# Ternary weights and u turned by transposing DMAs, chunk 0 turned on TensorE, and a reordered start in a fused token block

### What is the reference?

```python
def _L0_attn_ref(x, Wf, Wi, Wh):
    log_f = jax.nn.log_sigmoid(jnp.einsum('btd,ed->bte', x, Wf))
    log_i = jax.nn.log_sigmoid(jnp.einsum('btd,ed->bte', x, Wi))
    log_tilde_h = log_g(jnp.einsum('btd,ed->bte', x, Wh))
    ...
    log_h0_plus_b_star = jax.lax.associative_scan(jnp.logaddexp, log_values - a_star, axis=1)
    return jnp.exp(a_star + log_h0_plus_b_star)[:, 1:]

def _bitlinear(x, w_latent):
    scale = jnp.clip(jnp.mean(jnp.abs(w_latent), axis=1, keepdims=True), 1e-05, None)
    tern = jnp.clip(jnp.round(w_latent / scale), -1.0, 1.0)
    return x @ (tern * scale).T

def _L0_ffn_ref(x, fast_b, w_fc, w_proj, u, v, gate):
    h = _bitlinear(x, w_fc) + gate * (x @ v.T @ fast_b.T @ u.T)
    r = jnp.maximum(h, 0.0)
    return _bitlinear(r * r, w_proj)

h = nan_to_num(take(embed_table, ids))
h = h + _L0_attn_ref(_layernorm(h), Wf, Wi, Wh)
out = h + _L0_ffn_ref(_layernorm(h), fast_b, w_fc, w_proj, u, v, gate)
```

### Which lines change?

- The ids of chunk 0 are loaded in a layout of their own, so that its gather starts from them directly; the gather signals tile by tile, and VectorE bounds and measures tiles 0 and 1, then 2, then 3.
- Chunk 0's normalised rows (before the gates, and again before fc) are turned by TensorE in float32 and split into high and low parts from PSUM; the transposing DMA does so from chunk 1 on. Hidden states of chunks 0 and 1 are turned whole on TensorE, with no pass through DRAM.
- fc (scaled on ScalarE first), u and proj are turned by transposing DMAs; the TensorE transposes and the ScalarE copies of them are gone. u_parts is float16 and made by two instructions.
- Steps 0, 1 and 2 have orders of their own. Chunk 1's transposes are issued before anything else of the queue's steps; chunk 2 is normalised ahead of the clips of chunk 0; the hidden states of chunk 0 are turned within the gates of chunk 1; in step 2 the projection of chunk 0 comes after all six gate products.
- From step 3 on ScalarE evicts cand_sig, cand_lin, inp, forget in this order (before: forget, inp, cand_sig, cand_lin), and VectorE scans ahead of scaling and emitting an older chunk's output; scan(1) comes ahead of the guard.

```diff
+            sp.dma_start(ids0_sb[:, :], ids.rearrange("b (h p) -> p (b h)", p=P)[:, 0:TILES],
+                         allow_slow_non_contiguous=True).then_inc(ids0_in, 16)
             sp.dma_start(ids_sb[:, :], ids.rearrange("b (h p) -> (b h) p", p=P)).then_inc(ids_in, 16)
...
-            turn_rows(0, 0, 0)
+            def turn_fc(half):
+
+                g = slice(4 * half, 4 * half + 4)
+                sp.wait_ge(fc_scaled, 4 * half + 4)
+                sp.dma_start_transpose(fc_t[:, g, :, :].rearrange("p g k f -> p (g k) f"),
+                                       fc_b[:, g, :].rearrange("p g d -> p (g d)")).then_inc(fc_landed[half], 16)
+
+            def turn_u():
+                sp.wait_ge(u_split, 2)
+                sp.dma_start_transpose(low_u[:, :].rearrange("p (g f) -> p g f", g=FC),
+                                       u_parts[:, :, :, :, :].rearrange("p g a b r -> p (g a b r)")).then_inc(u_landed, 16)
+
+            def turn_proj(k):
+
+                sp.wait_ge(pj_ready, k + 1)
+                sp.dma_start_transpose(proj_t[:, :, k * P:(k + 1) * P], pj_c[:, k, :]).then_inc(pj_landed, 16)
...
+                if isinstance(n, int) and n == 0:
+                    turn_rows(0, 1, 1)
+                    turn_fc(0)
+                    turn_u()
+                    turn_fc(1)
+                    return
+                if isinstance(n, int) and n == 1:
+                    sp.wait_ge(gate_done, 6)
+                    turn_rows(0, 2, 0)
+                    for k in range(KD):
+                        turn_proj(k)
+                    return
+                sp.wait_ge(fc_done, FC * (n - 1))
+                pass_on(sp, sp_passed, n)
+                turn_rows(1, n - 1, 0)
                 if known_below(n, N):
...
-            def gather(c, par):
-
-                for j in range(TILES):
+            def gather(c, par, tiles=range(TILES)):
+
+                for j in tiles:
+                    landed = gathered_first[j] if isinstance(c, int) and c == 0 else gathered[par]
                     pool.indirect_dma_start(
                         rows_raw[:, par, j, :], None, table,
                         bass.IndirectOffsetOnAxis(ap=idx_now[:, par, j:j + 1], axis=0),
-                        bounds_check=V - 1, oob_is_err=False).then_inc(gathered[par], 16)
+                        bounds_check=V - 1, oob_is_err=False).then_inc(landed, 16)
 
...
+            pool.wait_ge(idx0_ready, 1)
+            pool.wait_ge(raw_cleared, 1)
+            gather(0, 0)
+            pool.wait_ge(consts_ready, 3)
+            pool.wait_ge(a_summed, 1)
+            pool.tensor_tensor(a_norm[:, :], a_ss[:, :], plus_half[:, :], ALU.pow).then_inc(a_rooted, 1)
             pool.wait_ge(idx_ready, 1)
-            for c in range(3):
-                if c == 2:
-                    root(0, 0)
-                    clear(2, 0)
-                fetch_index(c, c % 2)
-                gather(c, c % 2)
+            fetch_index(1, 1)
+            gather(1, 1)
+            root(0, 0)
+            clear(2, 0)
+            fetch_index(2, 0)
+            gather(2, 0, (0, 1))
+            root(0, 1)
+            gather(2, 0, (2, 3))
...
+                if start:
+                    clear(3, 1)
+                    fetch_index(3, 1)
+                    gather(3, 1)
+                    root(1, 0)
+                    return
+                if first:
+                    root(0, 2)
+                    clear(4, 0)
+                    fetch_index(4, 0)
+                    gather(4, 0)
+                    return
...
+            sum_fc(range(3))
             for b in range(3):
                 act.wait_ge(w_turned, b + 1)
                 act.activation(w_hi[:, :, :, :].rearrange("p k g e -> p (k g e)")[:, b * 512:(b + 1) * 512],
                                bank[b][:, :], ACT.Copy).then_inc(w_hi_ready, 1)
-
-            act.wait_ge(pj_in, 16)
-            for k in range(KD):
-                act.activation(pj_a[:, k, :], pj_raw[:, k, :], ACT.Abs, accum_out=pj_s[:, 0, k:k + 1])\
-                    .then_inc(abs_summed, 1)
+            sum_fc(range(3, FC))
...
-                wait(act, x_lo_ready[k], c)
+                if isinstance(c, int) and c == 1:
+                    act.wait_ge(cols_turned[k], TILES)
...
+            def cols_high(k):
+
+                for q in range(2):
+                    act.wait_ge(cols_turned[k], 2 * q + 2)
+                    act.activation(x_part(k, 0, 0)[:, 2 * q:2 * q + 2, :, :], turned_cols(q), ACT.Copy)\
+                        .then_inc(cols_hi[k], 1)
+
+            def scale_fc(half):
+
+                act.wait_ge(fc_ready, 4 * half + 4)
+                act.wait_ge(u_scaled, 1)
+                for g in range(4 * half, 4 * half + 4):
+                    act.activation(fc_b[:, g, :], fc_b[:, g, :], ACT.Copy, scale=u_inv[:, g:g + 1]).then_inc(fc_scaled, 1)
+
             normalise(0, 0, h0[:, 0, :, :])
-            x_high(0, 0)
+            cols_high(0)
...
+                def evict_low():
                     evict(n, 0, 2, cand_sig, ACT.Sigmoid)
                     evict(n, 0, 3, cand_lin, ACT.Identity, 0.5)
-                    if known_below(n, N - 1) and not first:
+                    evict(n, 0, 1, inp, ACT.Sigmoid)
+                    evict(n, 0, 0, forget, ACT.Sigmoid)
+
+                if start:
+                    evict(0, 0, 0, forget, ACT.Sigmoid)
+                    evict(0, 0, 1, inp, ACT.Sigmoid)
+                    normalise(0, 1, h0[:, 1, :, :])
+                    x_high(0, 1)
+                    evict(0, 0, 2, cand_sig, ACT.Sigmoid)
+                    evict(0, 0, 3, cand_lin, ACT.Identity, 0.5)
+                    evict(0, 1, 0, forget, ACT.Sigmoid)
+                    evict(0, 1, 1, inp, ACT.Sigmoid)
+                    evict(0, 1, 2, cand_sig, ACT.Sigmoid)
+                    evict(0, 1, 3, cand_lin, ACT.Identity, 0.5)
+                    scale_fc(0)
+                    act.wait_ge(pj_in, 16)
+                    for k in range(KD):
+                        act.activation(pj_a[:, k, :], pj_raw[:, k, :], ACT.Abs, accum_out=pj_s[:, 0, k:k + 1])\
+                            .then_inc(abs_summed, 1)
+                    return
+                if first:
+                    evict_low()
+                    evict(1, 1, 0, forget, ACT.Sigmoid)
+                    evict(1, 1, 1, inp, ACT.Sigmoid)
+                    normalise(1, 0, h1[:, 0, :, :])
+                    cols_high(1)
+                    scale_fc(1)
+                    evict(1, 1, 2, cand_sig, ACT.Sigmoid)
+                    evict(1, 1, 3, cand_lin, ACT.Identity, 0.5)
+                    low_high(0)
+                    normalise(0, 2, h0[:, 0, :, :])
+                    x_high(0, 2)
+                    back(1)
+                    return
+                if second:
...
+            low_rank_product()
+            pe.wait_ge(w_scaled, 6)
...
+            turn_low_rank()
+
+            def turn_normed(k):
+
+                for j in range(TILES):
+                    pe.wait_ge(normed_ready[k], j + 1)
+                    for d in range(KD):
+                        ins = pe.transpose(turned_rows[:, j, d * P:(d + 1) * P], normed[k][:, j, d * P:(d + 1) * P],
+                                           ident[:, :])
+                    ins.then_inc(cols_turned[k], 1)
+
+            turn_normed(0)
...
+            def low_rank(n, m, front):
+                if isinstance(n, int) and n == 1:
+                    pe.wait_ge(cols_lo[1], 2)
+                    pe.wait_ge(low_a_ready, 1)
                 else:
-                    pe.wait_ge(pj_copied, b - 1)
-                for f in range(2):
-                    for k in range(KD):
-                        ins = pe.transpose(y_ps[:, 2 * (b % 2) + f, k * P:(k + 1) * P],
-                                           pj_raw[:, k, (2 * b + f) * P:(2 * b + f + 1) * P], ident[:, :])
-                ins.then_inc(pj_turned, 1)
-
-            def low_rank(n, m, front):
-                pe.wait_ge(x_landed[1], 32 * (m + 1))
-                if isinstance(n, int) and n == 1:
-                    pe.wait_ge(low_a_ready, 1)
+                    pe.wait_ge(x_landed[1], 32 * m)
                 if front:
-                    pe.wait_ge(gate_taken, 8 * n + 1)
+                    pe.wait_ge(gate_taken, 8 * n + 4)
...
+            def turn_hidden(c, parts):
+
+                pe.wait_ge(scanned, 4 * (c + 1))
+                wait(pe, h1_ready, c)
+                for j in range(TILES):
+                    for e in parts:
+                        ins = pe.transpose(turned_rows[:, j, e * P:(e + 1) * P],
+                                           hid[:, e, j * P:(j + 1) * P], ident[:, :])
+                ins.then_inc(hid_turned, 1)
...
-                    pe.wait_ge(x_landed[0], 32 * (n + 1))
+                    if start:
+                        pe.wait_ge(cols_lo[0], 2)
+                        pe.wait_ge(w_lo_ready, 3)
+                    else:
```

(203 more changed lines are left out.)

336 lines of the change are left out of this document (113 added, 223 removed).

### Where does the old version spend its time?

One profiled execution on the slowest core, in us unless ns is written; L12 is line 12 of the kernel. 1 busy time (PEld: TensorE's weight loads), 2 busy tenths in 40 slices (PEclk: granted clock), 3 DMA queues, 4 the chain that ended last, 5 costly groups with the idle time before them and its releaser, 6 DMA issues.

```text
span 963.6 us, 17439 instructions
## 1 busy us (share of the span) xinstructions
PE 896.2 (93%) x5185; PEld 510.2 (53%) x5185; DVE 747.0 (78%) x1314; ACT 785.1 (81%) x1159; POOL 430.5 (45%) x459
## 2 busy tenths in 40 slices
PE   1566999999999999999999999999999999999976
PEld 1233555554555555555555555555555555555544
DVE  6667788787788887877788878878888787888653
ACT  3437789888888898888888988888889888888765
POOL 6532455444455544444555444445554544433120
PEclk9979999999999999999999999999999999999999
DMA  4222243324322333333233333332333333322320
GB/s 138 45 54 50 48 85 81 88 72 94 92 60 76 87 79 80 82 92 93 59 77 85 79 81 80 93 92 61 76 88 77 81 81 92 93 60 69 82 76 22
DMA packets 232410, 74.69 MB, mean 78 GB/s; under 512 B 206918, under 2 KB 226960, under 8 KB 232384
## 3 DMA queue, kind: packets, MB, share of 16 engines
q1 hardware_dynamic: 226240, 70.16, 30.2%
q0 software_dynamic: 6144, 4.21, 2.0%
HBM read 28.20 MB, written 25.17 MB: 55 GB/s over the span
## 4 chain that ended last, share of the span: by engine, by line
DMA 19%; DVE 19%; issue 15%; PE 13%; ACT 12%; SPq 10%; POOL 9%; ACTq 1%; DVEq 0%; POOLq 0%
DMA hid_rows<-spill 11%; SPq L290 9%; DMA spill<-hid_blocks 6%; POOL rstd L353 5%; PE bank L679 5%; ACT normed L418 5%; PE y_ps L653 4%; DVE stats L805 4%; DVE hid L1011 4%; POOL minus_mean L350 3%; PE bank L723 3%; DVE hid_blocks L1018 2%; DVE cand L992 2%; DVE h L1077 2%; ACT cand_lin L456 2%
## 5 line engine op out<-in xcount | busy, mean ns | idle before, releaser
L723 PE MATMUL bank<-x_cols,fc_t 128*128 128x512 f16 x1024 | 265.6, 382 | 0.7 <-issue 0.7
L679 PE MATMUL bank<-x_cols,w_hi 128*128 128x512 f16 x768 | 232.1, 384 | 32.6 <-DMA x_cols<-x_rows 30.8
L348 POOL TENSOR_SCALAR var_eps<-moments 128x4 f32<-128x4 f32 x64 | 61.3, 959 | 414.0 <-DVE moments L809 413.9
L679 PE MATMUL bank<-x_cols,w_lo 128*128 128x512 f16 x768 | 231.1, 383 | 0.0
L653 PE MATMUL y_ps<-proj_t,sq_hi 128*128 128x256 bf16 x1024 | 225.5, 273 | 3.7 <-DVE sq_lo L956 3.5
L653 PE MATMUL y_ps<-proj_t,sq_lo 128*128 128x256 bf16 x1024 | 225.5, 273 | 0.0
L338 POOL DMA_INDIRECT rows_raw<-table,idx_now x128 | 154.0, 1203 | 59.5 <-issue 31.0
L465 ACT ACTIVATE relu<-bank,relu_scale 128x512 f32<-128x512 f32 x256 | 165.5, 687 | 14.0 <-PE bank L727 14.0
L418 ACT ACTIVATE normed<-h,shift,rstd 128x256 f32<-128x256 f32 x256 | 132.7, 596 | 44.2 <-POOL shift L356 44.1
L723 PEld LDWEIGHTS bank<-x_cols,fc_t 128*128 128x128 bf16 x1024 | 100.7, 98 | 115.4 <-issue 3.8
L956 DVE TENSOR_TENSOR sq_lo<-sq,sq_hi 128x1024 f16<-128x1024 f32 x128 | 150.3, 1214 | 11.2 <-ACT sq L478 11.1
(11 more groups left out here) (133 smaller groups left out, 938.1 us busy)
## 6 DMA issues: line engine op xcount, KB each, us to landing
out<-out_sb SPq DMA_DIRECT2D x32, 512.0 KB, 3.0
spill<-hid_blocks SPq DMA_DIRECT2D x32, 256.0 KB, 2.0
hid_rows<-spill SPq DMA_DIRECT2D x128, 64.0 KB
rows_raw<-table,idx_now POOLq DMA_INDIRECT x128, 2.7
x_cols<-x_rows SPq DMA_TRANSPOSE x128, 2.8
sq<-w_fc SPq DMA_DIRECT2D x1, 1024.0 KB, 7.3
pj_raw<-w_proj SPq DMA_DIRECT2D x1, 1024.0 KB, 9.5
w_raw<-wf SPq DMA_DIRECT2D x1, 256.0 KB, 2.9
```

Source lines behind the costliest of these rows:

```text
L679: ins = pe.matmul(bank[gate_bank[p]][:, :], w[:, k, q, :], x_part(0, par, part)[:, :, k, :], start=(k == 0 and w is w_hi and part == 0), s ...
L723: pe.matmul(dst[:, :], fc_t[:, k, f * P:(f + 1) * P], x_part(1, 0, part)[:, :, k, :], start=(k == 0 and part == 0), stop=False)
```

### How fast was the old version?

| what | value |
|---|---|
| time, median of 3 runs (lowest to highest) | 964.39 us (963.3 to 968.18) |
| the profiled execution: its own time, its span | 965.65 us, 963.6 us |
| busy: TensorE, its weight loads | 896.2 us (93%), 510.2 us (53%) |
| busy: VectorE, ScalarE, GpSimd | 747.0 us (78%), 785.1 us (81%), 430.5 us (45%) |
| mean granted clock of TensorE | 0.987 |

### What happened to the run time?

Faster: a run takes 3.4% less time than it did.

The changed kernel takes 933.62 us (933.05 to 934.38, 4 runs) against 965.43 us of the kernel before on the same chips (963.3 to 968.18): a ratio of 0.9663, 95% interval 0.9639 to 0.9687. The profiled execution has a span of 931.4 us, 32.2 us less than before.

The account below looks back on a forecast made before the run. TensorE was taken to bound the steady part, so only the start could gain: chunk 2's gates 23 us sooner, less 2 us for step 2, gave 964.4 - 21 = 943.4 us; predicted 943.5 us, range 934 to 955.

Parts of the forecast that it names:

- the first one: In the steady part, TensorE bounds the kernel, so the new eviction and scan order there was given nothing.
- 2 us had been taken off: In step 2, a deduction of 2 us from the 23 us gain, for waits in its reordered work.
- one window of 30 us: In the steady part, TensorE 29.99 of 30 us busy at full clock, read as TensorE being the bound.
- one lump of 32 us: Chunk 1's to chunk 2's gates: 32 instead of 40 us, without weight turning, the 4.37 us wait and half the slow stretch.
- The three waits named: At the start: chunk 0's gates 6 us sooner, chunk 1's 14 us (the 6 included), chunk 2's 23 us in all.
- the 3.83 us: Before chunk 1's gates: their transposes are issued behind the fetch of hid_rows, 3.83 us after its last issue.

### Why the direction and the start were right and the size was not

**The forecast was 943.5 us with a range of 934 to 955 us; measured were 933.62 us.** The step that failed is the first one: that TensorE bounds the loop (step 3 on), so that the new eviction and scan order gains nothing there. It gained 8.0 us in the traces, the largest part of a miss of 11.2 us (32.2 us between the spans, 21 forecast). The rest is small: 1.3 us more in the start, 1.2 us in step 2, the unrolled step with chunk 2's gates (0.8 us lost where 2 us had been taken off), and 0.7 us at the end.

**What gained in the loop.** Before, a step lasted 27.57 us in the mean, not the 27.28 us that TensorE's work needs. A recurrence ran around TensorE: normalise, evict, candidate and value, scan, spill, fetch of hid_rows, residual, moments, shift, normalise; one turn of it, looked at in the trace, was 27.86 us long (185.17 to 213.03 us). The transposes of the next chunk's rows are issued behind the fetch in the same queue, so TensorE felt it as a wait for x_cols. The change starts the scan 2.7 us sooner in the step: the 1.2 us of scaling an older output stand behind it now, and the candidate's evictions come first. With ScalarE's old order of evictions and VectorE's old order (scaling ahead of the scan) both put back from step 3 on and all else kept, the kernel took 942.17 us, against 933.62 us; a step lasted 27.66 us although the start was as fast as the new one. With only VectorE's old order it took 935.85 us, with only ScalarE's 933.62 us: either new order nearly suffices. With only ScalarE's old order every step lasted 27.28 us, so the second new order had nothing left to gain; with only VectorE's old order the mean was 27.40 us, most of it one wait of 1.89 us early in the loop.

**Why the profile was misread.** The forecast took one window of 30 us with 29.99 us busy as the whole loop. That window lies ahead of the loop's first visible wait; from 200 to 900 us the trace has nine waits of 0.2 to 1.1 us before gate products, 4.6 us in all. And busy time hides a part of each: at the step of 27.94 us the trace shows 0.49 us idle, but the step is 0.66 us over 27.28; at that of 28.53 us it shows 1.08 us idle for 1.25. So 0.17 us of each wait count as busy, since the record of a matmul reaches into the next one: two gate products are shown as 0.60 us long, but the next begins 0.44 us after their start (207.38 and 207.82 us). Waits shorter than this show nowhere, and so the nine make only 6.1 us (4.6 + 9 x 0.17) of the 8.0. The page before had a plainer sign: of the chain of waits that ended last, TensorE was 13%, DMA and VectorE 19% each; in the changed kernel TensorE is 91% of it. The distance from one step's first gate product to the next shows all of it: 28 x 0.287 = 8.0 us.

**An operation that nobody waits for can stand in the way.** A scan with its inputs ready at 192.4 us started at 193.42 us, behind the 1.21 us of scaling an older output, which nobody waited for yet. The Trainium skill states this in "PSUM — Partial Sum Buffer", section "Engine vs sequencer instructions": the ScalarE, VectorE and GpSimd queues are "strict FIFO". The trace agrees, with those 1.21 us.

**The start was right.** Forecast were chunk 0's gates at 25 us, chunk 1's at 41 us and chunk 2's at 73 us; measured were 24.95, 40.70 and 71.61 us, against 30.79, 55.47 and 95.87 us before. That is 24.3 us of the 32.2 us between the two spans, forecast as 23. The last leg, from chunk 1's gates to chunk 2's, was one lump of 32 us for several causes; it measured 30.9 us, and no run splits it, so its nearness does not show that each of these causes was sized rightly. The three waits named did shrink: chunk 0's columns no longer pass the transposing DMA, chunk 1's transposes are issued from 34.44 us instead of 50.59 us, where they stood behind the fetch of the hidden rows, and the wait of 4.37 us before chunk 2's gates is gone. (Before, they were issued 1.3 us after the fetch's last issue at 49.33 us; the 3.83 us that the forecast puts there are the time from that issue until the rows had landed.) TensorE's granted clock was 0.50 from 50 to 60 us before, which is 1.2 GHz; TensorE had idled 3.84 us until 47.94 us and then another 6.41 us until 55.47 us. After the change the clock falls too, but later and for less long (0.56 from 56 to 60 us, 0.59 from 60 to 64 us, behind idle times of 1.93 and 1.42 us); from 44 to 100 us its mean was 0.82 before and is 0.94 after.

**But no single move makes the start.** In the kernel before, with chunk 1's transposes issued first and nothing else, the time stayed (ratio 1.0011, 0.9995 to 1.0026): the gates started sooner and then waited 9.18 us for an eviction behind a normalisation in ScalarE's list. The forecast's reading, that the issue order holds chunk 1's gates, was true of their first product only. With hidden states on TensorE and ScalarE's list reordered too, 3.0 us were gained. With fc, u and proj turned by DMAs (and u prepared in fewer instructions), 5.7 us. These two sum to 8.7 us by the ratios, and brought chunk 2's gates 2.5 and 5.0 us sooner, against 24.3 us of the full start, 5.8 of which lie ahead of chunk 0's gates and in neither. How the rest splits among the reordered lists of the first three steps was not measured.

**TensorE or DMA for turning.** The Trainium skill, in "VectorE: DVE Perf Modes", section "The three transpose paths", gives 390 ns for a 128x128 bfloat16 block on TensorE and 1309 ns through the DMA's crossbar. The runs agree in direction, for a chunk of float32 rows split into two parts: from the start of normalising chunk 0's hidden rows to the product that needs them, 4.0 us over TensorE in the changed kernel and 7.5 us over the DMA in the one with hidden states on TensorE and the old turning of rows. For the weights, the kernel before with its transposes and copies replaced by DMAs was still faster (ratio 0.9941); that the DMA takes nothing from TensorE is a likely reason, not one that a run singles out.

### What carries over to other kernels?

Take the loop's period from the distance between the same instruction of successive steps, over all steps, and compare it with the bound engine's work per step; one busy window does not show a loop bound by a recurrence. A small share of the busiest engine in the chain of waits (13% here) is a first sign of one. If the period is longer, look in the engines' lists for work that nobody waits for standing ahead of a link of the recurrence, and move it behind; stop when the period has reached the bound. In a start-up of several engines an early issue in one queue may pay nothing by itself, as here: look for what the lists behind it (evictions, normalisation, transposes) hold ahead of the work that it was meant to free.

### What did the runs show that had not been expected?

Waits of TensorE shorter than about 0.17 us do not show as idle in the trace, and longer ones show 0.17 us too short (0.49 for 0.66, 1.08 for 1.25 us). Two separate reorderings, of ScalarE's evictions and of VectorE's scan, are worth 8.5 us together; undoing VectorE's alone cost 2.2 us (935.85 against 933.62 us, with overlapping intervals), undoing ScalarE's alone 0.0 us.
